# Perceiver layer: the first tile of the experts' stage in another order

## The chip, the cores and the metric

The kernel runs on one core of a Trainium2 chip. The metric is the device time of one execution in microseconds (us). Engines are named as in the profile: PE (TensorE, matmuls), PEld (its weight loads), DVE (VectorE), ACT (ScalarE), POOL (GpSimd, which also issues the indirect DMAs) and SP (SyncE, which issues the other DMAs in the order of its program).

## What is computed

`x` has 1024 rows of 256 numbers. Three residual layers follow one another; the third, a mixture of 8 experts, is the one that the change is in.

```python
x = x + _L0_xattn_ref(_layernorm(x), ctx_1024, ...)   # cross attention over 16 x 1601 context rows
x = x + _L0_attn_ref(_layernorm(x), ...)              # causal self attention, 16 heads
x = x + _L0_ffn_ref(_layernorm(x), ...)               # 8 experts, each row goes to its best 2

# _L0_ffn_ref(x, ...), E = 8 experts, H = 256, F = 512, K = 2
gout = x @ Wgate + bgate
topv, topi = jax.lax.top_k(gout, K)
combine = sum(one_hot(topi, E) * softmax(topv)[..., None], axis=-2)
z = (x @ W1[e] + b1[e]) * (x @ W2[e] + b2[e])
g = z @ Wg[e] + bg[e]
o = g * sigmoid(g) * (z @ Wl[e] + bl[e])
y = o @ W3[e] + b3[e]
result = sum over e of combine[:, e] * y
```

## The kernel before

The program runs the stages one behind the other: cross attention, self attention, `route` (the third layer norm, the two best experts of each row, and the place of each row in a list sorted by expert), and `experts`. A barrier stands between the stages. The work of this case is all in `experts`, which begins some 1420 us into the span.

**Tiles.** The sorted list is cut into 15 tiles of 256 rows, and each tile belongs to one expert. POOL writes the normalised rows to their places in a scratch tensor in HBM, `XG` (`routed_scratch` in the profile), by 16 indirect DMAs (L1839), and each later tile reads its 256 rows from there. Tile 0 does not wait for that: PE gathers its rows by 16 matmuls with a matrix of zeros and ones (L1945). A semaphore `sent` counts the 16 scatters.

**One tile.** All matmuls run three times over a high and a low part of both operands (`three_passes`, L145 to L147). ACT makes the high part of a matrix (`high`, `wh`, L1984) and DVE the low part (`low`, `wl`, L2050). The weights of an expert come in four pieces, numbered in the code: piece 0 is W1 with W2 (1 MB), piece 1 is Wg (1 MB), piece 2 is Wl (1 MB), piece 3 is W3 (0.5 MB). The raw buffer `wr` exists once, so SP issues piece n of a tile when the low part of piece n of the tile before is made (`w_low[n]`); `wh` and `wl` exist twice. For a tile, PE does:

- `first`: 4 transposes of the rows into `pt`, from which ACT makes `xh` (L1958) and DVE `xl` (L2042);
- `products`: 48 matmuls into `pp`; ACT adds a bias (`x1`, L1997), DVE multiplies the two products (`z`, L2058), and `z` is split by ACT (`zh`, L1967) and DVE (`zl`, L2066);
- `gate`: 96 matmuls into `pp`; ACT makes `tanh` and `g` (L2021, L2023), DVE `u` and `o` (L2074, L2078), and `o` is split again (L1975, L2087);
- `outputs`: 24 matmuls into `py`, which DVE and ACT turn into `y` (L2107, L2011), and POOL adds to the output by two indirect DMAs (L1862).

**Order.** It is written out by hand: on every engine `tiles` calls `step(-1)`, `step(0)`, `step(1)` and so on, and step i holds on PE `products(i + 1)`, `outputs(i - 1)`, `first(i + 2)`, `gate(i)`. So before the change PE does, at the start: the gather of tile 0, products(0), first(1), products(1), first(2), gate(0), products(2), outputs(0), first(3), gate(1), ... . On SP, step(-1) begins with the read of tile 1's rows (`tile_rows`, L1771), which waits until all 16 scatters are `sent`, and the loads of tile 1's weights stand behind it.

## Time and profile before

| | |
|---|---|
| median of 3 runs | 1774.45 us (1774.0 to 1775.4) |
| profiled execution | 1775.78 us |
| its span, first to last instruction | 1774.0 us |
| mean granted PE clock | 0.975 of full speed |
| PE busy | 1672.3 us, 94% of the span |
| PEld / DVE / ACT / POOL busy | 78% / 83% / 70% / 11% |

The page cuts the span into 40 slices of 44.35 us and gives the busy share of each in tenths. Slice 33 of the first row, with a 5, is the one from 1419 us on, in which the experts' stage starts:

```profile
PE   6899999999999999999999999999989549999995
DVE  6799999899999999899998999888546548888882
PEclk9999999999999999999999999999999869999997
```

PE is at 9 in nearly all slices, so what happens beside a busy PE costs nothing, and time is to be had where its digit is low. A timeline gives for each instruction (or run of equal ones) its start, its length and, in brackets, how long the engine was idle before it and what ended that.

### The profile page before, as it was taken

The numbers are of one execution on the slowest core, as the hardware profiler recorded it, in microseconds if no ns is written. First come the engines' busy times: TensorE is split into PE (matmuls) and PEld (weight loads), VectorE is DVE, ScalarE is ACT, GpSimd is POOL, SyncE is SP. The second block draws the span as 40 slices with busy tenths as digits, with TensorE's granted clock in tenths as the row PEclk, the third lists the DMA queues.
The fourth block names the chain that finished last, engine by engine and source line by source line (L and its number), as shares of the span: only waits on it lengthen the run. The fifth ranks groups of instructions, "written<-read, shape, count | busy, mean of one in ns | idle before, by whom it ended". The sixth has DMA issues, their size and how long they took to land. (4 is left out here: it accounts for less than half of the span.)

```text
span 1774.0 us, 32001 instructions
## 1 busy us (share of the span) xinstructions
PE 1672.3 (94%) x9230; PEld 1381.8 (78%) x9230; DVE 1471.5 (83%) x2944; ACT 1238.8 (70%) x2238; POOL 198.9 (11%) x190
## 2 busy tenths in 40 slices
PE   6899999999999999999999999999989549999995
PEld 4678888888888888888888888887556339999995
DVE  6799999899999999899998999888546548888882
ACT  4677877878778787777877877876425336777772
POOL 0000000000000000000000000004002251223222
PEclk9999999999999999999999999999999869999997
DMA  7822231222312222222222223011751067777751
GB/s 280 315 70 80 64 92 56 75 78 65 89 56 82 74 80 77 65 79 73 77 71 80 64 78 108 26 36 60 257 183 71 31 216 223 226 206 229 225 168 21
DMA packets 178722, 199.82 MB, mean 113 GB/s; under 512 B 23504, under 2 KB 138464, under 8 KB 178656
## 3 DMA queue, kind: packets, MB, share of 16 engines
q1 hardware_dynamic: 173568, 192.94, 34.8%
q0 software_dynamic: 5088, 6.07, 2.1%
q8 instruction: 34, 0.56, 0.1%
q14 instruction: 32, 0.26, 0.1%
HBM read 153.98 MB, written 44.99 MB: 112 GB/s over the span
## 5 line engine op out<-in xcount | busy, mean ns | idle before, releaser
L918 ACT ACTIVATE s<-score,rnow 128x512 f32<-128x512 f32 (+1 forms) x416 | 286.8, 689 | 248.5 <-PE score L147 244.3
L145 PE MATMUL score<-qsh,tl 128*128 128x512 f32 (+1 forms) x832 | 331.7, 399 | 7.2 <-DVE tl L995 5.7
L146 PE MATMUL score<-qsl,th 128*128 128x512 f32 (+1 forms) x832 | 326.3, 392 | 0.0
L145 PE MATMUL acc<-ph,cl 128*128 128x512 f32 (+1 forms) x832 | 324.7, 390 | 1.4 <-DVE pl L964 1.4
L147 PE MATMUL score<-qsh,th 128*128 128x512 f32 (+1 forms) x832 | 325.9, 392 | 0.0
L146 PE MATMUL acc<-pl,ch 128*128 128x512 f32 (+1 forms) x832 | 324.3, 390 | 0.0
L147 PE MATMUL acc<-ph,ch 128*128 128x512 f32 (+1 forms) x832 | 324.1, 390 | 0.0
L958 DVE TENSOR_TENSOR s<-s,misc 128x512 f32<-128x512 f32 (+1 forms) x416 | 281.2, 676 | 9.3 <-PE misc L869 8.0
L964 DVE TENSOR_TENSOR pl<-s,ph 128x512 fp32r<-128x512 f32 (+1 forms) x416 | 286.0, 688 | 2.1 <-ACT ph L896 1.9
L896 ACT ACTIVATE ph<-s 128x512 fp32r<-128x512 f32 (+1 forms) x416 | 259.1, 623 | 6.3 <-PE acc L147 6.1
L901 ACT ACTIVATE s<-s 128x512 f32<-128x512 f32 (+1 forms) x416 | 258.5, 621 | 2.4 <-DVE s L958 2.4
L976 DVE TENSOR_TENSOR top<-top,s 128x512 f32<-128x512 f32 (+1 forms) x352 | 240.1, 682 | 6.0 <-ACT s L918 5.8
L145 PEld LDWEIGHTS acc<-ph,cl 128*128 128x128 f32 (+1 forms) x832 | 156.2, 188 | 38.8 <-issue 2.3
L145 PEld LDWEIGHTS score<-qsh,tl 128*128 128x128 f32 (+1 forms) x832 | 153.7, 185 | 41.6 <-POOL cl L788 5.4
L147 PEld LDWEIGHTS score<-qsh,th 128*128 128x128 f32 (+1 forms) x832 | 153.5, 184 | 37.3
L146 PEld LDWEIGHTS acc<-pl,ch 128*128 128x128 f32 (+1 forms) x832 | 156.3, 188 | 33.0
L147 PEld LDWEIGHTS acc<-ph,ch 128*128 128x128 f32 (+1 forms) x832 | 156.2, 188 | 32.8
L146 PEld LDWEIGHTS score<-qsl,th 128*128 128x128 f32 (+1 forms) x832 | 153.8, 185 | 34.4
L226 POOL TENSOR_TENSOR rstd<-ve,halfpow 128x13 f32<-128x13 f32 x16 | 38.9, 2429 | 1031.0 <-DVE ve L222 1031.0
L2050 DVE TENSOR_TENSOR wl<-wr,wh 128x2048 fp32r<-128x2048 f32 (+1 forms) x60 | 120.0, 2020 | 20.0 <-ACT wh L1984 20.0
L145 PE MATMUL pp<-e_zh,wl 128*128 128x256 f32 x480 | 134.0, 279 | 0.0
L146 PE MATMUL pp<-e_zl,wh 128*128 128x256 f32 x480 | 132.9, 277 | 0.0
(251 smaller groups left out, 2910.1 us busy)
## 6 DMA issues: line engine op xcount, KB each, us to landing
raw<-in_ctx_in SPq DMA_DIRECT2D x192, 128.0 KB, 2.1
turned<-in_turned_in SPq DMA_DIRECT2D x48, 512.0 KB, 3.7
wr<-in_W SPq DMA_DIRECT2D x45, 512.0 KB, 5.3
queries_scratch<-stage SPq DMA_DIRECT2D x32, 512.0 KB, 3.8
qr<-queries_scratch SPq DMA_DIRECT2D x64, 256.0 KB, 3.5
outputs_scratch<-o SPq DMA_DIRECT2D x64, 256.0 KB, 2.9
at<-outputs_scratch SPq DMA_DIRECT2D x16, 1024.0 KB, 8.1
wr<-in_Wg SPq DMA_DIRECT2D x15, 1024.0 KB, 7.1
```

The source lines that it names most:

```text
L145: pe.matmul(out, wl, mh, start=first, stop=False, **more)
L146: pe.matmul(out, wh, ml, start=False, stop=False, **more)
L147: return pe.matmul(out, wh, mh, start=False, stop=last, **more)
L226: pool.tensor_tensor(self.rstd[:, :], self.ve[:, :], halfpow[:, 0:KT], ALU.pow).then_inc(c_rstd, 1)
L896: act.activation(ph[0:n, ring(t), :], s[0:n, u, t, :], ACT.Copy).then_inc(p_high, 1)
L901: act.activation(s[0:n, u, t, :], s[0:n, u, t, :], ACT.Exp, scale=SCALE).then_inc(expd, 1)
L918: act.activation(s[0:n, u, t, :], score[0:n, slot(0, u, t) % 2, :], ACT.Copy, scale=rnow[0:n, t:t + 1]).then_inc(copied, 1)
L958: v.tensor_tensor(s[0:n, u, t, :], s[0:n, u, t, :], misc[0:n, u], ALU.subtract).then_inc(shifted, 1)
L964: v.tensor_tensor(pl[0:n, ring(t), :], s[0:n, u, t, :], ph[0:n, ring(t), :].bitcast(F32), ALU.subtract).then_inc(p_low, 1)
L976: v.tensor_tensor(top[0:n, :], top[0:n, :], s[0:n, u, t, :], ALU.max).then_inc(maxed, 1)
L2050: v.tensor_tensor(wl[:, b, parts[n]], wr[:, parts[n]], wh[:, b, parts[n]].bitcast(F32), ALU.subtract).then_inc(w_low[n], 1)
```

## The change

All of it is in `experts`, in the part before tile 2.

- PE: the gate matmuls of tile 0 stand between products(0) and first(1) (`first_gate`), no longer behind first(2). They do all of Wg first, which needs only piece 1, and then all of Wl. For this the waits on `pp` are placed anew.
- ACT: in step(-1), before products(0) is worked off, only piece 1 of tile 0 is split; pieces 2 and 3 and piece 0 of tile 1 come behind tile 0's `zh`, then tanh and g of tile 0, then `xh` of tile 1.
- DVE: the low part of piece 1 stands ahead of the first product, those of pieces 2 and 3 and of tile 1's piece 0 behind `zl`; then u and o of tile 0; then `xl` of tile 1.
- On ACT and DVE the loop over tanh, g, u and o is moved as it stands into a function `gates(i, b)`, which step(-1) calls for tile 0 and step(1) and later steps call for their own tile.
- `o` of each tile lies in `res_x`, rows 2 to 5, in place of `xw`. DVE no longer waits for `sent` before it writes `o`, and waits for `stored` (the copy of `res_x` to the output) there.
- SP: the two bias loads of tile 0 stand behind its W1 and W2; tile 1's biases, W1, W2 and Wg stand ahead of the read of its rows, and so ahead of the wait for `sent`.
- POOL: `halfg` of tile 0 is made behind the 8th scatter, not behind the 16th.

```diff
--- before.py
+++ after.py
@@ -1690,9 +1690,9 @@
         x1 = sb("e_x1", [P, 2, MT], F32)
         z = sb("e_z", [P, FC, MT], F32)
 
-        assert MT == DIM and FC <= TT
+        assert MT == DIM and MT // P + FC <= TT
         xn = xw[:, :, 0:DIM]
-        o = xn[:, 0:FC, :]
+        o = res_x[:, MT // P:MT // P + FC, :]
         tags = sb("e_tags", [P, 2, MT // P, TAGS], F32)
         slot, near = sb("e_slot", [P, MT // P], F32), sb("e_near", [P, MT // P], F32)
         tile_step, is_first = sb("e_tile_step", [P, MT // P], F32), sb("e_is_first", [P, MT // P], F32)
@@ -1803,13 +1803,18 @@
                 def step(i, b, h):
                     if on(i + 1):
                         e1 = expert(i + 1)
-                        gate_biases(i + 1, 1 - b, e1)
+                        if not isinstance(i, int) or i >= 0:
+                            gate_biases(i + 1, 1 - b, e1)
                     if on(i + 2):
                         e = expert(i + 2)
-                        tile_rows(i + 2, b)
+                        early = isinstance(i, int) and i == -1
+                        if not early:
+                            tile_rows(i + 2, b)
                         first_biases(i + 2, b, e)
                         weights(i + 2, 0, e)
                         weights(i + 2, 1, e)
+                        if early:
+                            tile_rows(1, 1)
                     if on(i):
                         row_tags(i, b)
                     if on(i + 1):
@@ -1819,9 +1824,11 @@
                         weights(i + 2, 3, e)
 
                 e0 = expert(0)
-                for n in range(4):
+                weights(0, 0, e0)
+                first_biases(0, 0, e0)
+                gate_biases(0, 0, e0)
+                for n in range(1, 4):
                     weights(0, n, e0)
-                first_biases(0, 0, e0)
                 tiles(sp, step)
 
             @block.gpsimd
@@ -1834,10 +1841,18 @@
                           allow_small_or_imprecise_dtypes=True).then_inc(numbered, 1)
                 pool.wait_ge(point5_made, 2)
                 pool.wait_ge(numbered, 2)
+                def half_gate(i, b, h):
+                    pool.wait_ge(bg_in[1 - b], 16 * (h + 1 if b == 0 else h + 2))
+                    wait(pool, tanh_done, FC * (i - 1))
+                    pool.tensor_tensor(halfg[:, 1 - b], bias[:, 1 - b, 2 * FC:3 * FC], point5[:, :], ALU.mult
+                                       ).then_inc(b_half, 1)
+
                 for i in range(TT):
                     for k in range(TOP):
                         pool.indirect_dma_start(XG, bass.IndirectOffsetOnAxis(ap=place[:, k, i:i + 1], axis=0),
                                                 xw[:, i, :], None).then_inc(sent, 16)
+                    if i == 3:
+                        half_gate(0, 1, -1)
 
                 def weigh(i, b):
                     if not on(i):
@@ -1863,11 +1878,8 @@
                                                 None, compute_op=ALU.add).then_inc(landed[t], 16)
 
                 def step(i, b, h):
-                    if on(i + 1):
-                        pool.wait_ge(bg_in[1 - b], 16 * (h + 1 if b == 0 else h + 2))
-                        wait(pool, tanh_done, FC * i)
-                        pool.tensor_tensor(halfg[:, 1 - b], bias[:, 1 - b, 2 * FC:3 * FC], point5[:, :], ALU.mult
-                                           ).then_inc(b_half, 1)
+                    if on(i + 1) and i >= 0:
+                        half_gate(i + 1, b, h)
                     weigh(i, b)
                     scatter(i - 1, 1 - b)
 
@@ -1896,7 +1908,9 @@
                     for f in range(FC):
                         wait(pe, o_done, FC * (i - 2) + f + 1)
                         if isinstance(i, int) and i == 1:
-                            pe.wait_ge(z_done, f + 1)
+                            pe.wait_ge(o_done, f + 1)
+                        if isinstance(i, int) and i == 2:
+                            pe.wait_ge(z_done, FC + f + 1)
                         for k in range(2):
                             for c in range(DC):
                                 m = three_passes(pe, pp[:, f, k, :], w1(wh, b, k, c, f), w1(wl, b, k, c, f),
@@ -1932,12 +1946,27 @@
                                                  zh[:, b, c, :], zl[:, b, c, :], c == 0, c == FC - 1)
                         m.then_inc(g_made, 1)
 
+                def first_gate():
+
+                    for k in range(2):
+                        pe.wait_ge(w_low[1 + k], 1)
+                        if k == 0:
+                            pe.wait_ge(z_low, 2)
+                        for f in range(FC):
+                            for c in range(FC):
+                                m = three_passes(pe, pp[:, f, k, :], wgl(wh, 0, k, c, f), wgl(wl, 0, k, c, f),
+                                                 zh[:, 0, c, :], zl[:, 0, c, :], c == 0, c == FC - 1)
+                            if k == 1:
+                                m.then_inc(g_made, 1)
+
                 def step(i, b, h):
                     products(i + 1, 1 - b)
+                    if isinstance(i, int) and i == -1:
+                        first_gate()
                     outputs(i - 1, 1 - b)
                     first(i + 2, b, h + 1)
-                    gate(i, b)
-
+                    if not isinstance(i, int) or i != 0:
+                        gate(i, b)
 
                 for i in range(TT):
                     pe.wait_ge(hot_made, i + 1)
@@ -2000,9 +2029,15 @@
                                 high_z(i + 1, 1 - b, 0)
                     if after_first:
                         high(i + 1, 1 - b, 2)
-                    first(i + 2)
+                        first(i + 2)
                     high_z(i + 1, 1 - b, 1)
+                    if not after_first:
+                        high(0, 0, 2)
+                        high(0, 0, 3)
                     high(i + 2, b, 0)
+                    if not after_first:
+                        gates(0, 0)
+                        first(1)
                     if on(i - 1):
                         act.wait_ge(biased, i)
                         act.wait_ge(weighed, i)
@@ -2012,25 +2047,27 @@
                                            ).then_inc(scaled, 1)
                     if after_first:
                         high(i + 1, 1 - b, 3)
-                    if on(i):
...
                 high(0, 0, 0)
                 act.wait_ge(turned, 1)
                 act.activation(xh[:, 0, :], pt[:, 0, :], ACT.Copy).then_inc(x_half, 1)
                 act.activation(xh[:, 1, :], py[:, 0, :], ACT.Copy).then_inc(x_high, 1)
-                for n in range(1, 4):
-                    high(0, 0, n)
+                high(0, 0, 1)
                 tiles(act, step)
 
             @block.vector
@@ -2089,15 +2126,27 @@
 
                 def step(i, b, h):
                     low_o(i - 1, 1)
-                    product(i + 1, 1 - b, 0)
-                    low(i + 1, 1 - b, 1)
+                    if isinstance(i, int) and i == -1:
+                        low(0, 0, 1)
+                        product(0, 0, 0)
+                    else:
+                        product(i + 1, 1 - b, 0)
+                        low(i + 1, 1 - b, 1)
                     product(i + 1, 1 - b, 1)
                     product(i + 1, 1 - b, 2)
                     low_z(i + 1, 1 - b, 0)
                     product(i + 1, 1 - b, 3)
-                    low(i + 1, 1 - b, 2)
-                    first(i + 2)
+                    if not isinstance(i, int) or i >= 0:
+                        low(i + 1, 1 - b, 2)
+                        first(i + 2)
                     low_z(i + 1, 1 - b, 1)
+                    if isinstance(i, int) and i == -1:
+                        low(0, 0, 2)
+                        low(0, 0, 3)
+                        low(1, 1, 0)
+                        v.wait_ge(stored, 32)
+                        gates(0, 0)
+                        first(1)
                     if on(i - 1):
                         v.wait_ge(y_made, i)
                         v.wait_ge(b3_in[1 - b], 16 * (h + 1 if b == 1 else h))
@@ -2107,8 +2156,9 @@
                         v.scalar_tensor_tensor(out=y0[:, :, :], in0=py[:, :, :], scalar=0.5,
                                                in1=y_bias[:, 1 - b, :].unsqueeze(1).broadcast_to([P, MT // P, DIM]),
                                                op0=ALU.mult, op1=ALU.add).then_inc(biased, 1)
-                    low(i + 2, b, 0)
-                    low(i + 1, 1 - b, 3)
+                    if not isinstance(i, int) or i >= 0:
+                        low(i + 2, b, 0)
+                        low(i + 1, 1 - b, 3)
                     if on(i):
                         v.wait_ge(tags_in[b], 16 * (h + 1))
                         if isinstance(i, int) and i == 0:
@@ -2119,8 +2169,10 @@
                         for t in range(MT // P):
                             wait(v, landed[t], 16 * (i - 1))
                         v.tensor_tensor(row[:, b, :], tags[:, b, :, 0], near[:, :], ALU.max).then_inc(indexed, 1)
-                    if isinstance(i, int) and i == 0:
-                        v.wait_ge(sent, 16 * TT * TOP)
+                    if not isinstance(i, int) or i > 0:
+                        gates(i, b)
+
+                def gates(i, b):
                     for f in range(FC):
                         gated(i, b, f)
                         if f == 2:
```

DVE, from the low part of tile 0's rows on. Before (`wl` of 128x2048 is, in this order, piece 1 and piece 2 of tile 0 and piece 0 of tile 1; `wl` of 128x1024 is piece 3):

```order
L2141 TENSOR_TENSOR e_xl<-py,e_xh 128x256
L2058 SCALAR_TENSOR_TENSOR e_z<-pp,e_bias,e_x 128x256
L2050 TENSOR_TENSOR wl<-wr,wh 128x2048
L2058 SCALAR_TENSOR_TENSOR e_z<-pp,e_bias,e_x 128x256 x2
L2066 TENSOR_TENSOR e_zl<-e_z,e_zh 128x512
L2058 SCALAR_TENSOR_TENSOR e_z<-pp,e_bias,e_x 128x256
L2050 TENSOR_TENSOR wl<-wr,wh 128x2048
L2042 TENSOR_TENSOR e_xl<-pt,e_xh 128x512
L2066 TENSOR_TENSOR e_zl<-e_z,e_zh 128x512
L2050 TENSOR_TENSOR wl<-wr,wh 128x2048
L2050 TENSOR_TENSOR wl<-wr,wh 128x1024
```

and now (in the changed file `wl` is L2087, `e_z` L2095, `e_zl` L2103, `e_u` L2111, `e_xl` of later tiles L2079):

```order
L2193 TENSOR_TENSOR e_xl<-py,e_xh 128x256
L2087 TENSOR_TENSOR wl<-wr,wh 128x2048
L2095 SCALAR_TENSOR_TENSOR e_z<-pp,e_bias,e_x 128x256 x3
L2103 TENSOR_TENSOR e_zl<-e_z,e_zh 128x512
L2095 SCALAR_TENSOR_TENSOR e_z<-pp,e_bias,e_x 128x256
L2103 TENSOR_TENSOR e_zl<-e_z,e_zh 128x512
L2087 TENSOR_TENSOR wl<-wr,wh 128x2048
L2087 TENSOR_TENSOR wl<-wr,wh 128x1024
L2087 TENSOR_TENSOR wl<-wr,wh 128x2048
L2111 SCALAR_TENSOR_TENSOR e_u<-e_tanh,e_g 128x256
L2115 SCALAR_TENSOR_TENSOR res_x<-pp,e_bias,e_u 128x256
L2111 SCALAR_TENSOR_TENSOR e_u<-e_tanh,e_g 128x256
```

Piece 1 has moved ahead of all four products, three `wl` in a row stand behind `e_zl`, and the `u` and `o` of tile 0's gate follow them, ahead of `e_xl` of tile 1.

ACT, from the second half of tile 0's `e_xh` on. Before:

```order
L2031 ACTIVATE e_xh<-py 128x256
L1984 ACTIVATE wh<-wr 128x2048 x2
L1984 ACTIVATE wh<-wr 128x1024
L1997 ACTIVATE e_x<-pp,e_bias 128x256 x3
L1967 ACTIVATE e_zh<-e_z 128x512
L1997 ACTIVATE e_x<-pp,e_bias 128x256
L1958 ACTIVATE e_xh<-pt 128x512
L1967 ACTIVATE e_zh<-e_z 128x512
L1984 ACTIVATE wh<-wr 128x2048 x2
```

and now:

```order
L2069 ACTIVATE e_xh<-py 128x256
L2013 ACTIVATE wh<-wr 128x2048
L2026 ACTIVATE e_x<-pp,e_bias 128x256 x3
L1996 ACTIVATE e_zh<-e_z 128x512
L2026 ACTIVATE e_x<-pp,e_bias 128x256
L1996 ACTIVATE e_zh<-e_z 128x512
L2013 ACTIVATE wh<-wr 128x2048
L2013 ACTIVATE wh<-wr 128x1024
L2013 ACTIVATE wh<-wr 128x2048
L2059 ACTIVATE e_tanh<-pp,e_halfg 128x256
L2061 ACTIVATE e_g<-pp,e_bias 128x256
L2059 ACTIVATE e_tanh<-pp,e_halfg 128x256
```

Two of the three splits that stood ahead of the first `e_x` have moved behind `e_zh`, and tile 0's tanh and g follow at once.

SP, from tile 0's W1 and W2 on, to tile 1's Wl. Before (ISA rows are register work of a DMA; `TENSOR_LOAD owner` reads the expert's number):

```order
L1781 ISA
L1781 DMA e_bias<-in_Bias 128x8
L1765 TENSOR_LOAD owner
L1765 ISA x2
L1771 DMA e_xg<-routed_scratch 128x2x256
L1776 ISA
L1776 DMA e_bias<-in_Bias 128x8
L1790 ISA
L1790 DMA wr<-in_W 128x2x512 x2
L1790 ISA
L1790 DMA wr<-in_Wg 128x4x512
L1801 ISA
```

and now:

```order
L1765 TENSOR_LOAD owner
L1765 ISA x2
L1765 TENSOR_LOAD owner
L1765 ISA x2
L1776 ISA
L1776 DMA e_bias<-in_Bias 128x8
L1790 ISA
L1790 DMA wr<-in_W 128x2x512 x2
L1790 ISA
L1790 DMA wr<-in_Wg 128x4x512
L1771 DMA e_xg<-routed_scratch 128x2x256
L1801 ISA
```

The read of the rows, `e_xg<-routed_scratch`, which waits for `sent`, stood ahead of tile 1's biases, W1, W2 and Wg, and stands behind them.

## Rows read from the trace of the kernel before

**Rows 1.** Timeline, PE: start us, length us, instruction, count, idle before and its releaser.

```profile
1257.58 4.99 PE L1068 MATMUL pv<-at,raw 128*64 128x512 f32 x16 [2.62 <-PEq L732]
...
1432.50 0.38 PE L145 MATMUL pp<-e_xh,wl 128*128 128x256 f32 x1 [1.74 <-DVE e_xl L2141]
...
1451.97 1.12 PE L1888 MATMUL pt<-ident,e_xg 128*128 128x128 f32 x4 [13.55 <-DMA e_xg<-routed_scratch]
...
1460.14 0.55 PE L145 MATMUL pp<-e_xh,wl 128*128 128x256 f32 x1 [7.05 <-issue]
...
1468.00 0.60 PE L1888 MATMUL pt<-ident,e_xg 128*128 128x128 f32 x4
...
1468.36 0.37 PE L145 MATMUL pp<-e_zh,wl 128*128 128x256 f32 x1
...
1479.35 0.28 PE L145 MATMUL pp<-e_xh,wl 128*128 128x256 f32 x1
```

**Rows 2.** Waits of PE from 1480 us to the end: total us, times, longest.

```profile
PE py L145 <- DVE e_ol L2087: 6.9, 2, 3.6
```

**Rows 3.** Timeline, ACT, same columns, start of the experts' stage.

```profile
1432.59 1.92 ACT L1984 ACTIVATE wh<-wr 128x2048 fp32r<-128x2048 f32 x1 [1.13 <-DMA wr<-in_Wg]
...
1435.22 2.92 ACT L1984 ACTIVATE wh<-wr 128x2048 fp32r<-128x2048 f32 x2 [0.72 <-DMA wr<-in_Wl]
...
1438.05 0.82 ACT L1997 ACTIVATE e_x<-pp,e_bias 128x256 f32<-128x256 f32 x2
...
1441.65 0.63 ACT L1967 ACTIVATE e_zh<-e_z 128x512 fp32r<-128x512 f32 x1 [2.06 <-DVE e_z L2058]
...
1468.58 1.91 ACT L1984 ACTIVATE wh<-wr 128x2048 fp32r<-128x2048 f32 x1
```

**Rows 4.** Timeline, DVE, same columns, start of the experts' stage.

```profile
1438.94 2.28 DVE L2050 TENSOR_TENSOR wl<-wr,wh 128x2048 fp32r<-128x2048 f32 x1
...
1441.13 0.87 DVE L2058 SCALAR_TENSOR_TENSOR e_z<-pp,e_bias,e_x 128x256 f32<-128x256 f32 x2
...
1453.76 0.69 DVE L2042 TENSOR_TENSOR e_xl<-pt,e_xh 128x512 fp32r<-128x512 f32 x1 [8.16 <-ACT e_xh L1958]
...
1473.93 3.42 DVE L2050 TENSOR_TENSOR wl<-wr,wh 128x2048 fp32r<-128x2048 f32 x2
...
1481.09 0.48 DVE L2078 SCALAR_TENSOR_TENSOR xw<-pp,e_bias,e_u 128x256 f32<-128x256 f32 x1
```

**Rows 5.** Granted clock: stretch, its us, busy us of each engine, PEclk, DMA.

```profile
1255.00:1256.90 1.90, 0.00 (x0) 0.00 (x0) 0.23 (x1) 1.02 (x1) 0.00 (x0) 1.00 0.71 153
...
1257.00:1260.30 3.30, 2.73 (x8) 1.01 (x10) 1.21 (x1) 1.06 (x1) 0.00 (x0) 0.50 0.90 255
...
1430.80:1432.50 1.70, 0.00 (x0) 0.00 (x0) 1.65 (x3) 0.66 (x2) 1.70 (x1) 1.00 1.06 409
...
1438.30:1441.20 2.90, 0.12 (x2) 0.00 (x0) 2.66 (x3) 1.04 (x3) 2.60 (x2) 1.00 0.23 82
...
1460.20:1465.00 4.80, 4.80 (x23) 4.80 (x24) 2.39 (x3) 0.68 (x2) 0.00 (x0) 0.50 0.72 238
```

**Rows 6.** Timeline, POOL, start of the experts' stage.

```profile
1421.33 1.42 POOL L1839 DMA_INDIRECT routed_scratch<-xw,place  x1 [0.97 <-POOL e_near L1833]
...
1439.25 2.81 POOL L1839 DMA_INDIRECT routed_scratch<-xw,place  x1 [0.30 <-issue]
...
1446.73 0.96 POOL L1839 DMA_INDIRECT routed_scratch<-xw,place  x1 [0.30 <-issue]
```

**Rows 7.** Timeline, SP, DMA issues, start of the experts' stage.

```profile
1449.19 0.39 SPq L1771 DMA_DIRECT2D e_xg<-routed_scratch  x1
...
1450.28 0.90 SPq L1790 DMA_DIRECT2D wr<-in_W  x2
...
1464.40 0.89 SPq L1790 DMA_DIRECT2D wr<-in_W  x2
```

**Rows 8.** The page, DMA issues: count, KB each, median us from issue to landing.

```profile
wr<-in_W SPq DMA_DIRECT2D x45, 512.0 KB, 5.3
```

25 lines of the change are left out of this document (14 added, 11 removed).

## The prediction

> **What bounds the kernel now.** I read the page's 40 slices first: PE is busy nearly everywhere except in the slices around 1420 us, where the experts' stage starts. Then the timeline of PE there [rows 1]. After products(0), which end at 1438.4 (1451.97 less 13.55), PE stands for 13.55 us until tile 1's rows arrive (1451.97) and, after their transposes, for 7.05 us until products(1) can start (1460.14). From 1468.36 it does gate(0), and products(2) start at 1479.35; from there on PE has one instruction behind the other, and waits twice up to the end, 6.9 us in all, with no tile left behind it to work on [rows 2]. So what counts is one number, the start of products(2): PE's order from there on is the same in both kernels. Gate(0), 10.99 us (1468.36 to 1479.35), is work for which the 13.55 us hole has room, if its inputs are there.
>
> Then I read who releases those waits: SP issues the read of tile 1's rows at 1449.19, when the last scatter has landed, and W1 and W2 of tile 1 only behind it, at 1450.28 [rows 7]. POOL's last scatter starts at 1446.73 [rows 6]. ACT splits Wg of tile 0 from 1432.59 and Wl and W3 from 1435.22, and only at 1438.05 turns to products(0) [rows 3]; DVE makes the low part of Wg from 1438.94 [rows 4].
>
> **Step 1, when gate(0) can start.** Tile 0's rows, W1, W2 and their splits are as before, so products(0) start at 1432.50. Wg is issued behind two small bias loads. The DMA engines are full there, so I put its arrival 0.4 us later (between 0 and 0.8): ACT from 1433.0 to 1434.9 (1.92), DVE to 1437.2 (2.28) [rows 3, 4]. Then the products, by rows of the same forms: `z` 0.48, `x1` 0.41, `zh` 0.63, `x1` 0.41, `z` 0.48, `zh` 0.63, `zl` 0.69, with six hand-overs of 0.05 that is 4.0 us, so `zl` is ready at 1441.2 [rows 3, 4]. Taking the 2.92 us of Wl and W3 off ACT costs nothing: Wl is split from 1440.4 and its low part is ready at 1444.7, while PE is in Wg until 1446.7 at the earliest.
>
> **Step 2, the clock.** Between 1438.4 and 1441.2 PE is idle for 2.8 us. The clock was at its upper level (2.4 GHz) until 1441.2 in this very hole and at the lower (1.2 GHz) after. After another idle stretch of 2.62 us it had fallen 2.0 us after the last matmul, and was up again at 1260.4, 2.8 us after PE resumed at 1257.58; after 1.7 us idle it stayed up [rows 1, 5]. A fall is the likelier case. Its price is half the time spent low: 1.4 us by that row, and 2.2 us by products(1), which took 7.86 us (1460.14 to 1468.00) against some 5.7 for products(0) (1432.50 to 1438.4, less 0.2 of the last one's tail) [rows 1, 5]. I take 1.8: gate(0) ends at 1441.2 + 10.99 + 1.8 = 1454.0 (bounds 1452.2 and 1454.4).
>
> **Step 3, products(1).** Two things must be there. First, DVE has to finish tile 0's `o` ahead of `xl` of tile 1, as the order now stands: in the old place `o` ended at 1481.57, 2.2 us behind the gate's last matmul, and `xl` adds 0.69 [rows 1, 4]: 1454.0 + 2.9 = 1456.9. Second, tile 1's rows. From the issue of their read (1449.19) to the end of `xl` (1454.45) it took 5.3 us [rows 4, 7]. The issue waits for the last scatter, and this moves. A scatter takes POOL 0.96 us at a pitch of 1.27; where it starts while DVE subtracts two SBUF operands it ends 0.84 us behind DVE: 1439.25 + 2.81 = 1442.06, with DVE done at 1438.94 + 2.28 = 1441.22 [rows 4, 6]. Fifteen pitches of 1.27 are 19 us, and from the first scatter (1421.33) to the last it took 25.4, so 6.4 us are such stalls. Now DVE has Wl, W3 and tile 1's W1/W2 in a row there, 2.28 + 1.14 + 2.28 = 5.7 us from 1442.4 on, and `halfg` costs POOL 0.5. Walking the scatters along this gives a last start at 1448.9 and the read of the rows at 1451.3 (1449.2 if only one scatter is caught, 1452.9 if none gets in between the three), so `xl` at 1456.6. Both paths meet at about 1456.9.
>
> The stall is where a page speaks. The Trainium skill, SBUF — State Buffer, section "Who interferes with whom", says that a VectorE operation with two inputs in SBUF and a GpSimd operation that reads SBUF exclude each other for a whole instruction, whichever starts first. By that rule, the trace agrees on 1439.25, and three subtractions that leave no gap would be the late end of my walk.
>
> **Step 4, products(2), the new wait.** Gate(0) used to lie between products(1) and products(2), and behind it ACT and DVE prepared tile 2. This cover is gone. In the old trace products(1) start at 1460.14 and the low part of tile 2's W1/W2 is made from 1473.93 to 1476.2, 16.1 us later, 3.1 us before PE asked for it; the chain in front of it runs through the last `x1`, Wl of tile 1 on ACT (1468.58), its low part, `xl`, `zl` [rows 1 to 4]. It hangs on the end of products(1), which were 2.2 us slowed by the clock; at full clock it is 13.9 us. So products(2) can start at 1456.9 + 13.9 = 1470.8. PE stands in front of products(1) for about 2.5 us with four transposes in it; an even chance of the lower clock there, at 1.4, adds 0.7: 1471.5. In front of products(2) it is idle for some 8 us, so they start at the lower clock, at a price of 2.2.
>
> Tile 2's weights come in time: their issues end some 5.7 us behind the rows of tile 1 (1464.40 is as far into the old step), at 1457, and land in 5.3 us, at 1462.5; ACT asks for them at about 1466 [rows 7, 8].
>
> **The rest at nothing.** Tile 1's W1, W2 and Wg are issued 10 to 18 us earlier, beside the scatters; they are 2 MB, have until 1443.5 (W1/W2) and 1456 (Wg), and free the queue later. `o` in another tensor is the same instruction. The wait for `stored` is for a copy that `route` issues, before this stage begins; the wait for `sent` that is gone stood behind the low parts of 1473.93, long after `sent`. If W1/W2 of tile 1 came late they would hold tanh and u of tile 0, since they stand ahead of them; they are issued at 1432 and have 11 us.
>
> **The sum.** Products(2) behave as if started at 1471.5 + 2.2 = 1473.7, against 1479.35: 5.65 us gained. Profiled time 1775.78 - 5.65 = 1770.1. The three timed runs have a median of 1774.45, 1.3 below that execution, so the forecast is 1774.45 - 5.65 = 1768.8.
>
> **Rivals.**
> - *The short chain.* The clock holds in front of gate(0) and products(1), and the scatters slip through: gate(0) ends 1452.2, products(1) 1455.1, products(2) 1469.0, and with 1.4 for the clock 1470.4: 9 us gained, 1765.5. For it: the clock held to 1441.2, the very moment gate(0) starts. Against it: 2.62 us sufficed elsewhere [rows 1, 5].
> - *The scatters become the bound.* Rows at 1452.9, and the 2 MB of tile 1's weights beside them add 1 us to their landing: `xl` at 1459.2. PE has then been idle 5 us, products(1) run slow, the chain is 16.1: 1475.3 + 2.2 = 1477.5: 1.9 us gained, 1772.6. For it: 6.4 us of stalls already. Against it: POOL needs only one gap of DVE per scatter.
> - *Nothing is won.* Tile 2's W1/W2 land late, as they stand behind Wl and W3 of tile 1 in one queue and all three must wait for the rows' issue: three times the usual landing, 15.9 us, is 1472.9, with 1.92 and 2.28 for the split 1477.2, with the clock's 2.2 it is 1479.4: the old start, 1774.5. For it: the queue is as full as the scatters leave it. Against it: no such landing in the page's median of 5.3 [rows 8].
> - *Slower: the clock stays down.* PE's work comes in three bursts with holes between. Without any clock loss products(2) would start at 1469.0, a lead of 10.4 us. A matmul costs 0.21 us at the lower level (23 in 4.80 us) and 0.114 at the upper (96 in 10.99) [rows 1, 5], so from 110 half-clock matmuls out of 192 on, the change loses. All of them slow: gate(0) ends 1461.3, products(1) 1464.2, products(2) 1480.3 + 4.5: 5.4 us lost, 1779.9. Against it: from 1460.14 the clock was back within 5 us.
>
> **Chances.** Forecast 0.55 (its own range 1766.5 to 1771), short chain 0.18, scatters 0.15, nothing won 0.06, clock down 0.06. The range for 8 in 10 reaches from near the short chain to the scatters' case: 1764.8 to 1772.8. About 0.2%, 3.5 us, is what a measurement can tell from no change, so faster means under 1770.9: nearly all of the forecast, the short chain and a third of the scatters' case, 0.77. Within 0.2%: 0.16, from the rest of the scatters' case and most of nothing won. Slower: 0.07.
>
> **What would show it.** Right if PE starts gate(0)'s first matmul near 1441, has no wait over 3 us before products(1), waits some 8 us in front of products(2) with DVE's low part of tile 2's W1/W2 as the releaser, and starts these near 1471. Step 1 is wrong if gate(0) starts after 1443; step 2 if the clock of its first 4 us is at the upper level throughout; step 3 if tile 1's rows are read before 1449.5 or after 1453; step 4 if products(2) start less than 12 or more than 17 us behind products(1). The forecast as a whole is wrong if PE shows new waits behind products(2).

## The result, and the profile after

The changed kernel takes 1768.5 us (median of 5 runs, 1767.7 to 1771.4) where the kernel before takes 1774.5 (5 runs, 1773.8 to 1779.1): ratio 0.9966, 95% interval 0.9950 to 0.9982. It was forecast at 1768.8. Measured anew beside other kernels on another occasion, the same pair gave 1770.95 against 1775.98, ratio 0.9962 (0.9947 to 0.9976). A ratio, here and below, is an estimate of its own from all the runs and not exactly the quotient of the two medians (that of this second pair is 0.9972). The profiled execution took 1770.48 us, its span 1768.7 us, the mean granted clock is 0.978.

Three rows of the page, in 40 slices of 44.2 us:

```profile
PE   6899999999999999999999999999898668999995
DVE  6799999899998999989998999978545667888882
PEclk9899999999999999999999999999998888999998
```

The stage starts in slice 33. On PE that slice was a 4 (the description ahead of the prediction calls it the one with the 5; the 5 is its neighbour, slice 32) and is a 6 now, and slice 34 went from 9 to 8: idle time has gone from the one and some has come into the other. The timeline of PE shows what lies there (start, length, instruction, count, and in brackets the idle time before with its releaser):

```profile
1434.91 0.38 PE L145 MATMUL pp<-e_xh,wl 128*128 128x256 f32 x1 [2.32 <-DVE e_xl L2193]
...
1444.80 0.36 PE L145 MATMUL pp<-e_zh,wl 128*128 128x256 f32 x1 [2.56 <-DVE e_zl L2103]
...
1455.78 0.60 PE L1900 MATMUL pt<-ident,e_xg 128*128 128x128 f32 x4
...
1458.54 0.38 PE L145 MATMUL pp<-e_xh,wl 128*128 128x256 f32 x1 [2.16 <-DVE e_xl L2079]
...
1472.46 0.55 PE L145 MATMUL pp<-e_xh,wl 128*128 128x256 f32 x1 [7.76 <-issue]
```

The rows are, in this order, the first matmul of products(0), that of gate(0), tile 1's transposes, products(1) and products(2). The hole of 13.55 us in front of tile 1's transposes [rows 1] has gone: gate(0) lies in it. The wait of 7.05 us in front of products(1) is now 2.16. New is a hole of 7.76 us in front of products(2), where there was none.

The windows show the clock. The columns are the stretch, its length, the busy time of PE, PEld, DVE, ACT and POOL in it, and as the third from the end the granted clock (1.00 is 2.4 GHz, 0.50 is 1.2 GHz), then the DMA share and GB/s:

```profile
1434.90:1436.20 1.30, 1.29 (x11) 1.29 (x12) 0.05 (x1) 1.22 (x1) 1.11 (x3) 1.00 1.04 407
1436.25:1439.50 3.25, 3.25 (x17) 3.25 (x16) 2.59 (x2) 0.64 (x2) 2.72 (x2) 0.50 1.07 374
1444.80:1455.70 10.90, 10.90 (x96) 10.90 (x97) 7.67 (x8) 6.45 (x10) 3.54 (x2) 1.00 0.45 134
1458.60:1464.00 5.40, 5.40 (x48) 5.40 (x48) 3.27 (x4) 2.09 (x5) 2.03 (x1) 1.00 0.84 293
1472.50:1477.00 4.50, 4.50 (x21) 4.50 (x22) 2.83 (x6) 0.68 (x2) 0.96 (x3) 0.50 0.62 191
```

It was at its lower level in products(0), at its upper level for all of gate(0) and products(1), and low at the start of products(2).

**One scale for all kernels.** The stage begins at slightly different times, in code that the change does not touch: between 1418.6 and 1423.5 us into the span over 13 traces. So the times below are counted from the stage's first instruction on DVE (`e_u<-spots`), in us; this also takes out the scatter of what lies ahead of the stage. "Rows read" is SP's issue of the read of tile 1's rows; the others are the first matmul of each group. The start of outputs(0) says best what a kernel has won, since it holds the price of the clock in products(2) too, and behind it all kernels but one run alike: the rest of the stage took 287.4 to 289.4 us. The exception is `z_early_fill`, with 294.8 us, on which more below. Each row is one trace; the two traces of the kernel after differ by 1.0 us at outputs(0) and by 1.8 at products(2), so smaller differences between kernels say little.

| kernel | rows read | gate(0) | products(1) | products(2) | outputs(0) |
|---|---|---|---|---|---|
| before | 29.2 | 48.4 | 40.2 | 59.4 | 64.8 |
| after | 29.4 | 23.0 | 36.8 | 50.7 | 58.5 |
| after, traced again | 26.3 | 22.8 | 36.9 | 52.5 | 59.5 |
| weights early (`x_sp`) | 29.0 | 45.8 | 38.2 | 56.8 | 62.2 |
| weights and splits early (`x_split`) | 29.3 | 42.2 | 34.5 | 53.2 | 58.6 |
| after, weights late (`x_late`) | 29.9 | 21.2 | 46.4 | 62.9 | 71.3 |
| after, old order in gate(0) (`x_plain`) | 27.8 | 25.5 | 41.2 | 56.7 | 63.6 |
| after, filled (`y_fill`) | 30.2 | 21.2 | 35.1 | 49.7 | 55.4 |
| `y_first` | 31.2 | 21.0 | 36.4 | 49.6 | 57.9 |
| `y_first_fill` | 29.9 | 21.0 | 34.8 | 49.7 | 57.8 |
| `z_early` | 33.9 | 23.3 | 38.9 | 49.9 | 58.0 |
| `z_early_fill` | 32.0 | 21.0 | 37.3 | 49.3 | 54.9 |
| `x_split_fill` | 28.5 | 40.1 | 34.2 | 51.1 | 56.5 |

On this scale the change brings outputs(0) forward by 6.3 us in one trace and by 5.3 in the other, 5.8 in the mean, where 5.65 was forecast. In the profiled execution the span shrank by only 5.3 (1774.0 less 1768.7), because its stage began 1.8 us later; from the stage's start to the end it was 7.1 shorter.

The rows of DVE and POOL that answer to [rows 4] and [rows 6], and SP's to [rows 7], of the kernel after:

```profile
1445.76 5.63 DVE L2087 TENSOR_TENSOR wl<-wr,wh 128x2048 fp32r<-128x2048 f32 x3 [1.11 <-ACT wh L2013]
...
1457.40 0.48 DVE L2115 SCALAR_TENSOR_TENSOR res_x<-pp,e_bias,e_u 128x256 f32<-128x256 f32 x1
...
1457.80 0.68 DVE L2079 TENSOR_TENSOR e_xl<-pt,e_xh 128x512 fp32r<-128x512 f32 x1
...
1466.67 2.29 DVE L2087 TENSOR_TENSOR wl<-wr,wh 128x2048 fp32r<-128x2048 f32 x1 [1.07 <-ACT wh L2013]
...
1470.08 3.42 DVE L2087 TENSOR_TENSOR wl<-wr,wh 128x2048 fp32r<-128x2048 f32 x2
```

```profile
1445.03 0.96 POOL L1852 DMA_INDIRECT routed_scratch<-xw,place  x1 [0.30 <-issue]
...
1446.30 2.58 POOL L1852 DMA_INDIRECT routed_scratch<-xw,place  x1 [0.30 <-issue]
```

```profile
1434.36 0.89 SPq L1790 DMA_DIRECT2D wr<-in_W  x2
...
1451.14 0.38 SPq L1771 DMA_DIRECT2D e_xg<-routed_scratch  x1
...
1456.14 1.16 SPq L1790 DMA_DIRECT2D wr<-in_W  x2
```

On DVE: three `wl` in a row (Wl, W3 of tile 0, W1/W2 of tile 1), the last `o` of tile 0 at 1457.40, `xl` of tile 1 right behind it at 1457.80, the low part of tile 1's Wl, at 1466.67, and then that of tile 2's W1/W2 as the first of the pair from 1470.08 (2.28 of its 3.42 us). At its end, 1472.36, products(2) start, 1472.46; the profile itself names no releaser there (`issue`). On POOL: the last scatter, from 1446.30, is stretched from 0.96 to 2.58 us by the first of the three subtractions. On SP: tile 1's W1 and W2 are issued at 1434.36, ahead of the rows (1451.14), tile 2's at 1456.14.

### The profile page after: what moved, and what is told of

It reads as the page before. It is cut to its first block and busy times, and to the rows that moved or that the text cites. A ratio compares the mean times of both kernels' runs of the same rounds, so it can differ in the third digit from the quotient of the medians.

```text
span 1768.7 us, 32004 instructions
## 1 busy us (share of the span) xinstructions
PE 1675.7 (95%) x9230; PEld 1384.2 (78%) x9230; DVE 1472.7 (83%) x2944; ACT 1238.5 (70%) x2238; POOL 196.3 (11%) x190
## 3 DMA queue, kind: packets, MB, share of 16 engines
q1 hardware_dynamic: 173568, 192.94, 35.1%
## 5 line engine op out<-in xcount | busy, mean ns | idle before, releaser
L964 DVE TENSOR_TENSOR pl<-s,ph 128x512 fp32r<-128x512 f32 (+1 forms) x416 | 287.4, 691 | 2.0 <-ACT ph L896 1.8
L147 PEld LDWEIGHTS score<-qsh,th 128*128 128x128 f32 (+1 forms) x832 | 153.5, 184 | 37.3
L146 PEld LDWEIGHTS score<-qsl,th 128*128 128x128 f32 (+1 forms) x832 | 153.9, 185 | 34.4
L226 POOL TENSOR_TENSOR rstd<-ve,halfpow 128x13 f32<-128x13 f32 x16 | 38.9, 2428 | 1033.4 <-DVE ve L222 1033.4
L2087 DVE TENSOR_TENSOR wl<-wr,wh 128x2048 fp32r<-128x2048 f32 (+1 forms) x60 | 119.9, 2020 | 20.2 <-ACT wh L2013 20.2
```

The source lines that it names most:

```text
L146: pe.matmul(out, wh, ml, start=False, stop=False, **more)
L147: return pe.matmul(out, wh, mh, start=False, stop=last, **more)
L226: pool.tensor_tensor(self.rstd[:, :], self.ve[:, :], halfpow[:, 0:KT], ALU.pow).then_inc(c_rstd, 1)
L964: v.tensor_tensor(pl[0:n, ring(t), :], s[0:n, u, t, :], ph[0:n, ring(t), :].bitcast(F32), ALU.subtract).then_inc(p_low, 1)
L2087: v.tensor_tensor(wl[:, b, parts[n]], wr[:, parts[n]], wh[:, b, parts[n]].bitcast(F32), ALU.subtract).then_inc(w_low[n], 1)
```

## Experiments

They were measured in three groups, the `x_` kernels but `x_split_fill`, the `y_` kernels with `after_again`, and the `z_` kernels with `x_split_fill`, each group beside the kernel before on its own chip. A ratio is to that kernel, with a 95% interval; kernels of different groups are compared by their ratios. The first three pull the change apart, the next ones try its rivals, the last ones look for what it leaves on the table.

**Weights ahead of the wait, alone (`x_sp`).** The kernel before, with the main piece of SP's part of the change (tile 0's bias loads stay where they were):

```diff
-                        tile_rows(i + 2, b)
+                        early = isinstance(i, int) and i == -1
+                        if not early:
+                            tile_rows(i + 2, b)
                         first_biases(i + 2, b, e)
                         weights(i + 2, 0, e)
                         weights(i + 2, 1, e)
+                        if early:
+                            tile_rows(1, 1)
```

> The kernel before, with one part of the change alone: SP issues tile 1's W1, W2 and Wg ahead of the wait for the scatters. My account (what counts is when products(2) start, and each part moves it): tile 1's piece 0 is then split right behind xl and zl, DVE is done at about 1457.3 and products(1) start there, 2.8 us earlier than 1460.14; gate(0) and products(2) follow without a hole: about 1771.7 us. Rival A, the gain is gate(0) in the hole and nothing else: 1774.4. Rival B, the gain is the weights' early issue: 1768.5.

Outputs(0) started 2.6 us earlier than before. The timed runs can't tell that from nothing: 1773.75 us, ratio 0.9994 (0.9982 to 1.0007). The account expected 1771.7, its rival A 1774.4, and the runs lie nearer to the rival: products(1) came 1.9 us earlier, not 2.8. So a part of the gain belongs to SP's order, by the trace, and less than half.

**Weights and splits early, gate(0) in its old place (`x_split`).** `x_sp`, and on ACT and DVE the split of tile 1's W1/W2 ahead of tile 1's rows (ACT's shown; on DVE the low parts of W3 and of `z` go ahead as well):

```diff
                         high(i + 1, 1 - b, 2)
-                    first(i + 2)
+                        first(i + 2)
                     high_z(i + 1, 1 - b, 1)
                     high(i + 2, b, 0)
+                    if not after_first:
+                        first(1)
```

> As x_sp, and ACT and DVE split tile 1's piece 0 ahead of its xh and xl; gate(0) stays in its old place behind products(1). My account: products(1) start when xl is ready, 1454.5, 5.6 us earlier than before, at the lower clock as before; tile 2's piece 0 is ready at 1454.5 + 16.1 = 1470.6 and gate(0) ends at 1473.8, so products(2) start 5.6 earlier without a hole: 1768.9 us, that is nearly what the whole change gives, and moving the gate is worth only about 1 to 1.5 us more. Rival A (the gate in the hole is the gain): no better than 1773.

1769.7 us, ratio 0.9972 (0.9961 to 0.9983), and outputs(0) at 58.6: as early as in the whole change (58.5 and 59.5). PE of `x_split`, tile 1's transposes and products(1):

```profile
1454.14 1.12 PE L1892 MATMUL pt<-ident,e_xg 128*128 128x128 f32 x4 [13.75 <-DMA e_xg<-routed_scratch]
...
1456.67 0.58 PE L145 MATMUL pp<-e_xh,wl 128*128 128x256 f32 x1 [1.41 <-DVE e_xl L2048]
```

The hole of 13.75 us is still there in full, and yet the time is that of the whole change as far as the runs can tell: by the ratios the whole change is 1.1 and 1.8 us faster, which is inside their intervals. Gate(0) in the hole thus adds nothing that can be seen here (1 to 1.5 us were expected of it). It is the largest part of the edit, and what it fills in one place it opens in another: with gate(0) gone from between products(1) and products(2), PE stands there for 7.76 us in the whole change, until tile 2 is prepared.

**The change without SP's part (`x_late`).** The kernel after, with tile 1's weights behind the rows' read again:

```diff
-                        early = isinstance(i, int) and i == -1
-                        if not early:
-                            tile_rows(i + 2, b)
+                        tile_rows(i + 2, b)
...
-                        if early:
-                            tile_rows(1, 1)
```

> The changed kernel with SP's wait for the scatters back ahead of tile 1's biases, W1, W2 and Wg. My account: tile 1's piece 0 lands near 1458, and tanh, u and o of tile 0 stand behind its split on ACT and DVE, so products(1) start near 1466 instead of 1458.5, at the lower clock; products(2) near 1482 instead of 1472.5: 1778 us, slower than before the change. Rival A (the gate in the hole is the gain, the order on SP a detail): 1769 to 1771.

1781.9 us, ratio 1.0046 (1.0029 to 1.0062): slower than the kernel before, by 6.5 us at outputs(0), as expected, and by more than expected: on the scale of the table products(1) came at 46.4 (expected 44.2) and products(2) at 62.9 (expected 60.2). PE of `x_late` at products(1) and products(2), then DVE:

```profile
1465.94 0.58 PE L145 MATMUL pp<-e_xh,wl 128*128 128x256 f32 x1 [12.01 <-DVE e_xl L2075]
...
1482.50 0.55 PE L145 MATMUL pp<-e_xh,wl 128*128 128x256 f32 x1 [7.70 <-issue]
```

```profile
1458.92 2.29 DVE L2083 TENSOR_TENSOR wl<-wr,wh 128x2048 fp32r<-128x2048 f32 x1 [13.80 <-ACT wh L2009]
...
1465.20 0.68 DVE L2075 TENSOR_TENSOR e_xl<-pt,e_xh 128x512 fp32r<-128x512 f32 x1
```

Gate(0) is where the change puts it (21.2), but the low part of tile 1's W1/W2 starts only at 1458.92, and tanh, `u` and `o` of tile 0 stand behind it on ACT and DVE, so `xl` comes at 1465.20 and products(1) wait 12.01 us. The gate's move needs the weights' move; the weights' move does not need the gate's.

**Both matrices of gate(0) for each `f`, as elsewhere (`x_plain`).** The kernel after, with:

```diff
-                    for k in range(2):
-                        pe.wait_ge(w_low[1 + k], 1)
...
-                            if k == 1:
-                                m.then_inc(g_made, 1)
+                    pe.wait_ge(w_low[1], 1)
+                    pe.wait_ge(w_low[2], 1)
+                    pe.wait_ge(z_low, 2)
+                    for f in range(FC):
+                        for k in range(2):
...
+                        m.then_inc(g_made, 1)
```

> The changed kernel with tile 0's gate in the usual order, both matrices for each quarter of the columns, so that it waits for the low part of Wl too. My account: gate(0) starts when that is ready, 1448.1 instead of 1444.8, and all that follows shifts by 3.2 us, and the longer hole lets the clock fall, up to 2 us more: 1771.7 to 1773.7. Rival, products(1) are bound by the scatters and not by the gate: 1769.

1773.6 us, ratio 1.0002 (0.9988 to 1.0017). Outputs(0) start 4.1 to 5.1 us later than in the kernel after; 3.2 to 5.2 were expected. The first matmul of gate(0):

```profile
1446.73 0.55 PE L145 MATMUL pp<-e_zh,wl 128*128 128x256 f32 x1 [6.59 <-DVE wl L2086]
```

It waits 6.59 us for the low part of Wl, although Wg has been there. Without Wg done whole first, the whole gain is gone.

**The kernel after again (`after_again`).**

> The changed kernel once more, unchanged, to see how far its own trace moves. If the clock's falls and rises lie at other places of the program from run to run, products(0), gate(0) or products(1) run at the lower clock in another measure than before (then 3 us of products(0) and 4.7 us of products(2)), and the span moves by 1 to 3 us with them: 1767.5 to 1771.5. If the places are fixed by what PE does, the same rows come again.

Ratio 0.9962 (0.9947 to 0.9976). What differs in its trace is the clock above all (the scatters also ended earlier, the rows were read at 26.3, and nothing waited for them). Here it is in products(1) and in the hole ahead of products(2):

```profile
1461.00:1464.00 3.00, 3.00 (x16) 3.00 (x16) 2.36 (x2) 0.78 (x2) 0.00 (x0) 0.50 0.20 72
1472.00:1474.00 2.00, 0.00 (x0) 0.00 (x0) 2.00 (x3) 2.00 (x2) 0.00 (x0) 0.50 0.74 140
```

The clock fell in products(1), and products(2) started 15.6 us behind them, in place of 13.9. Between equal programs the clock falls in other places.

**The clock held up (`y_fill`).** The kernel after, with matmuls into a bank that nothing reads, in PE's holes; all work of the kernel is still done. 16 stand ahead of products(0), 10 ahead of gate(0), 12 ahead of products(1), 58 ahead of products(2):

```diff
+                def fill(n, b):
+                    for j in range(n):
+                        pe.matmul(idle[:, :], wh[:, b, 0:P], wh[:, b, 0:MT], start=True, stop=True)
```

> The changed kernel with 96 matmuls of no use, whose result nobody reads, in PE's four holes of the stage: 16 ahead of products(0), 10 ahead of gate(0), 12 ahead of products(1) and 58 ahead of products(2). My account: the holes stay as long, as ACT and DVE set them, but the clock stays up, which gives back 1.6 us in products(0) and 2.2 us in products(2): 1765 to 1767 us. Rival, the clock costs nothing, since the chain over ACT and DVE sets each start: 1768.5. Should the clock be down when the 58 start, they take 12 us and delay products(2) by 5: 1773.

1765.9 us, ratio 0.9938 (0.9925 to 0.9951), the fastest of all kernels here. PE at products(2), and the windows of products(0) and products(2):

```profile
1470.95 0.35 PE L145 MATMUL pp<-e_xh,wl 128*128 128x256 f32 x1 [0.85 <-issue]
```

```profile
1434.20:1439.70 5.50, 5.47 (x48) 5.47 (x49) 3.71 (x5) 2.79 (x5) 4.46 (x5) 1.00 1.05 381
1470.90:1476.60 5.70, 5.65 (x48) 5.68 (x49) 5.28 (x8) 2.66 (x6) 1.16 (x4) 1.00 0.60 172
```

The clock never falls in the stage once it has risen. Products(0) take 5.5 us and products(2) 5.7, against 7.85 in the kernel after; outputs(0) start 3.1 and 4.1 us earlier than in its two traces. That is what the clock cost the change in these traces; by the ratios it is 4.3 us, with an interval that reaches down to about 1. In this kernel products(2) wait for something else in part: ACT found tile 2's W1 and W2 not yet landed.

```profile
1466.61 4.66 ACT L2026 ACTIVATE wh<-wr 128x2048 fp32r<-128x2048 f32 x3 [1.13 <-DMA wr<-in_W]
```

**Tile 2's W1/W2 split ahead of tile 1's Wl (`y_first`).** The new wait in front of products(2) is for DVE's low part of tile 2's W1/W2, which stands behind the low part of tile 1's Wl. The kernel after, with both swapped on ACT and DVE (ACT's shown):

```diff
-                    if after_first:
+                    if ahead:
+                        high(2, 0, 0)
+                        first(2)
+                    elif after_first:
                         high(i + 1, 1 - b, 2)
                         first(i + 2)
                     high_z(i + 1, 1 - b, 1)
...
-                    high(i + 2, b, 0)
+                    if ahead:
+                        high(1, 1, 2)
+                    else:
+                        high(i + 2, b, 0)
```

> The changed kernel with, in step(0) on ACT and DVE, tile 2's piece 0 and xh, xl ahead of tile 1's piece 2. My account (the new wait ahead of products(2) is the chain through Wl of tile 1): tile 2's piece 0 has landed by 1464, ACT splits it from 1464.8, DVE until 1469.0, xl until 1469.6; products(2) start at 1469.7 instead of 1472.5: 1765.7 us. Rival, tile 2's piece 0 itself lands late (issued at 1456.1 to 1457.3, behind Wl and W3 of tile 1): no gain, 1768.5.

1767.9 us, ratio 0.9954 (0.9941 to 0.9967), which the interval does not part from the kernel after. Products(2) started at 49.6, 1.1 us earlier than in the first trace of the kernel after and 2.9 earlier than in the second. ACT of `y_first`, the last bias of the products and the split:

```profile
1462.52 0.46 ACT L2026 ACTIVATE e_x<-pp,e_bias 128x256 f32<-128x256 f32 x1
...
1465.03 1.91 ACT L2013 ACTIVATE wh<-wr 128x2048 fp32r<-128x2048 f32 x1 [2.06 <-DMA wr<-in_W]
```

ACT waits 2.06 us for the DMA: tile 2's W1 and W2 were issued at 1456.54 and landed at 1465.0, 8.5 us later, behind tile 1's Wl and W3 in the queue. This is the wait of the rival "nothing is won", which is real, but lay hidden behind the Wl split. With the holes filled as well (`y_first_fill`, 32 matmuls ahead of products(2)):

> Both: tile 2's piece 0 ahead, and the useless matmuls in the holes, 32 of them in the last, shorter one. If the two gains are of different kinds they add: 2.8 and 2 to 3.8 us, 1762 to 1764. If filling only helped because the last hole is long (7.8 us), it adds under 1 us to y_first.

1768.6 us, ratio 0.9960 (0.9947 to 0.9972); 1762 to 1764 were expected. 32 matmuls were too few: 4.68 us of idle time were left behind them, the clock fell in front of products(2) as ever, and outputs(0) came at 57.8. But the start of products(2) did not depend on them. ACT of `y_first_fill`, at the split of tile 2's W1/W2:

```profile
1463.38 1.91 ACT L2026 ACTIVATE wh<-wr 128x2048 fp32r<-128x2048 f32 x1 [3.78 <-DMA wr<-in_W]
```

Counted from the stage's start, tile 2's W1 and W2 landed at 44.7 (`y_first`), 44.8 (`y_first_fill`) and 45.4 (`y_fill`), and products(2) started at 49.6, 49.7 and 49.7, although products(1) started between 34.8 and 36.4. Once the other waits are shorter, this landing sets the start of products(2), and an earlier products(1) wins nothing.

**All of tile 1's weights ahead of the rows (`z_early`).** `y_first`, and on SP:

```diff
                         if early:
+                            weights(1, 2, e)
+                            weights(1, 3, e)
                             tile_rows(1, 1)
...
-                    if on(i + 2):
+                    if on(i + 2) and not (isinstance(i, int) and i == -1):
                         weights(i + 2, 2, e)
                         weights(i + 2, 3, e)
```

> As y_first, and SP issues tile 1's Wl and W3 ahead of the wait for the scatters too, so that nothing but the read of the rows stands behind it and tile 2's W1 and W2 follow soon. In y_first they landed 8.5 us behind their issue at 1456.5 and ACT waited 2.1 us for them. My account: they are issued some 2 us earlier and with the queue empty land 2 to 3 us earlier, ACT splits them right behind the last x1, and products(2) start 11.2 us behind products(1) instead of 13.2 in y_first and 13.9 in the changed kernel; outputs(0) start near 56 us behind the stage's start instead of 57.9: 2.5 us under the changed kernel. Rival, the landing is set by the 16 DMA engines being full: as y_first.

1768.7 us, ratio 0.9957 (0.9943 to 0.9970). Products(2) did come 11.1 us behind products(1), as expected (11.2), but products(1) came 2.1 us late. POOL's last long scatter and SP's issues:

```profile
1445.37 2.58 POOL L1854 DMA_INDIRECT routed_scratch<-xw,place  x1 [0.30 <-issue]
...
1447.14 0.37 SPq L1790 DMA_DIRECT2D wr<-in_Wl  x1
...
1454.52 0.38 SPq L1771 DMA_DIRECT2D e_xg<-routed_scratch  x1
```

The last scatter ended at 1447.95 on POOL, and the rows' read, which waits for its landing, was issued 6.6 us later, at 1454.52. In the kernel before these are 1.5 us apart, after 2.3. The 1.5 MB of Wl and W3, issued from 1447.14 on, go beside the scatters' last packets; with other work in PE's holes, in `z_early_fill`, it was 3.5 us. PE waits 0.77 us for the rows (the first of these rows), and then for `xl`:

```profile
1457.37 0.66 PE L1902 MATMUL pt<-ident,e_xg 128*128 128x128 f32 x4 [0.77 <-DMA e_xg<-routed_scratch]
...
1459.44 0.38 PE L145 MATMUL pp<-e_xh,wl 128*128 128x256 f32 x1 [1.41 <-DVE e_xl L2088]
...
1470.52 0.58 PE L145 MATMUL pp<-e_xh,wl 128*128 128x256 f32 x1 [4.91 <-DVE e_xl L2088]
```

It looks as if the late rows had made products(1) late. DVE shows that they did so by little:

```profile
1458.07 0.48 DVE L2124 SCALAR_TENSOR_TENSOR res_x<-pp,e_bias,e_u 128x256 f32<-128x256 f32 x1
1458.69 0.69 DVE L2088 TENSOR_TENSOR e_xl<-pt,e_xh 128x512 fp32r<-128x512 f32 x1
```

Tile 0's last `o` started at 37.5 from the stage's start, 1.9 us later than in the kernel after (35.6), and `xl` 0.6 us behind it, where the kernel after has 0.4. So 0.2 us of the 2.1 are the rows' and 1.9 are gate(0)'s: in this trace the clock fell in products(0) and again in gate(0).

```profile
1434.97:1438.30 3.33, 3.33 (x18) 3.33 (x17) 2.69 (x2) 1.00 (x2) 3.03 (x2) 0.50 1.07 372
1445.20:1448.50 3.30, 3.30 (x18) 3.30 (x17) 3.30 (x3) 2.33 (x2) 2.58 (x1) 0.50 0.38 64
```

Of the 2.8 us that the shorter chain won (11.1 against 13.9), 2.1 are given back in this way. With the holes filled (`z_early_fill`):

> As z_early, with the useless matmuls in the holes (16, 10, 12 and 42). The clock stays up, so products(0) and products(2) take 5.5 us each: outputs(0) start near 53.5 us behind the stage's start, against 55.4 in y_fill: about 1764 us, the fastest so far. Rival, the fill and the order do not add, as in y_first_fill: no better than z_early.

1771.6 us, ratio 0.9975 (0.9962 to 0.9987). Here the late rows do hold products(1): PE waits 2.16 us for them, the last `o` started at 34.0, and `xl`, which could have followed at 34.4, at 36.1. The clock fell in that wait. DVE:

```profile
1457.14 0.69 DVE L2101 TENSOR_TENSOR e_xl<-pt,e_xh 128x512 fp32r<-128x512 f32 x1 [1.58 <-ACT e_xh L2002]
```

Outputs(0) started at 54.9 (53.5 were expected), the earliest of all, and still the kernel is slower than `y_fill`: tile 3's transposes wait for their rows.

```profile
1482.17 1.12 PE L1903 MATMUL pt<-ident,e_xg 128*128 128x128 f32 x4 [3.34 <-DMA e_xg<-routed_scratch]
```

Products(3) came at 75.1 against 69.6 in `y_fill`: the 3.34 us, and 2.2 more in gate(1), which then started at the lower clock. A lead at outputs(0) counts only if nothing behind it waits.

**The gate's place with the clock taken out (`x_split_fill`).** `x_split`, with 16 matmuls ahead of products(0) and 110 in the hole of 13.75 us:

> As x_split (gate(0) in its old place, tile 1's weights early), with 16 useless matmuls ahead of products(0) and 110 in the 13.8 us hole behind them, so that the clock is up when products(1) start. My account: products(1) take 5.5 instead of 7.3 us, and no other hole follows, so outputs(0) start near 56.9 us behind the stage's start instead of 58.6. Against y_fill (55.4) that is what gate(0) in the hole is worth once the clock is taken out: 1.5 us. Rival, gate(0) in the hole is worth nothing: 55.4 here too.

1770.9 us, ratio 0.9965 (0.9950 to 0.9981). The clock never fell, and outputs(0) started at 56.5, against 55.4 in `y_fill`: with the clock up in both, gate(0) in the hole is worth 1.1 us in the traces. The timed runs say more: the ratios, 0.9965 and 0.9938, are 4.8 us apart, with intervals that together leave 1 to 8 us. The two kernels belong to different groups and have different numbers of filling matmuls, so what gate(0) in the hole is worth with the clock up stays open between these figures. The matmuls themselves brought outputs(0) of `x_split` 2.1 us forward in the traces, which the timed runs can't tell from nothing (0.9965 against 0.9972).

## Why the prediction was right

**What counts** was the start of products(2) with the clock's price on top, and it held: 6.3 and 5.3 us by the traces, 5.9 and 5.0 by the medians (6.0 and 6.7 by the ratios), where the sum was 5.65. No wait of PE came up behind products(2).

**Step 1 was 1.7 us off.** Counted from the stage's start, gate(0) was forecast at 21.2 and came at 23.0 and 22.8. The cause is in the clock row of products(0): after 2.32 us of idle time PE resumed, and 1.3 us later the clock was at the lower level for 3.3 us (in the second trace after 2.08 us, 1.7 us later, for 3.2 us); W1 and W2 also landed 0.9 and 0.7 late, which made products(0) 0.6 and 0.4 late. Where the clock stayed up in products(0), gate(0) came at 21.2 (`x_late`), 21.0 (`y_first`) and 21.2 (`y_fill`), so the rest of the step was right. The prediction's sign that this step would be wrong, a start after 1443, did show in the profile's own time (1444.80); 1.8 of the 3.6 us from 1441.2 are the later start of the stage.

**Step 2 had the right sum with its parts in another place.** It charged 1.8 us for a lower clock in gate(0), which ran at the upper level throughout: the loss had been taken in products(0). Gate(0) was forecast to end at 34.0 and ended at 34.0 and 34.2. The prediction's own sign that this step would be wrong, a clock at the upper level in the gate's first 4 us, did show. Where products(0) had kept the clock, gate(0) did lose it, as forecast: it took 12.6 us in `x_late` and 12.7 in `y_first`, in place of 10.98. In `z_early` both lost it. Gate(0) of `y_first`:

```profile
1441.50:1444.90 3.40, 3.40 (x17) 3.40 (x17) 2.60 (x2) 3.40 (x3) 2.88 (x2) 0.51 0.82 311
```

That the sum held is partly luck, since where the clock falls is not the program's alone.

**Step 3 was right by one of its two paths.** Products(1) were forecast at 36.9 and came at 36.8 and 36.9, released by `xl`, which stands right behind tile 0's last `o`. The other path, the scatters, ended earlier than forecast: the rows were read at 29.4 and 26.3, not at 31.3. This follows from step 1. The three subtractions were put at 22.4 and started at 24.0, and by then 15 of the 16 scatters had gone, so that one was left to be held: it ended at 1448.88, 0.84 behind the first subtraction's 1445.76 + 2.28, the lag of [rows 6]. (In the other trace the last one started 0.03 us behind the first subtraction and took 0.96, as one alone.) The sign for this step, rows read before 1449.5, stands at 29.5 on the scale of the table, and both traces are below it. Where step 1 went as forecast, the walk held too. POOL of `y_fill`, whose DVE made the three subtractions from 1443.47 to 1449.10:

```profile
1444.00 2.60 POOL L1853 DMA_INDIRECT routed_scratch<-xw,place  x1 [0.30 <-issue]
1446.90 3.03 POOL L1853 DMA_INDIRECT routed_scratch<-xw,place  x1 [0.30 <-issue]
```

Both scatters that were left are held, to 0.85 and 0.83 us behind a subtraction, and one of them gets in between two that stand back to back; the rows were read at 30.2, in `y_first` at 31.2. The rule of the Trainium skill, SBUF — State Buffer, "Who interferes with whom", that such a pair exclude each other for a whole instruction, fits the scatters that were held. It does not fit the one in the second trace of the kernel after: that scatter was not held, and the three subtractions took 5.69 us, only 0.06 more than 5.63. The same stands in the trace of `x_plain`. That the scatters' path did not end last made its error cost nothing.

**Step 4 was right.** Products(2) came 13.9 us behind products(1) with the clock up and 15.6 with it down; the forecast was 13.9 with 0.7 for an even chance. The price of the clock in products(2) was put at 2.2; they took 7.85 and 7.05 us against 5.44 in the kernel before, 2.4 and 1.6 more. The wait in front of them was put at some 8 us and is 7.76 and 7.70.

**What the prediction did not say** is which part earns the gain. It told the story of a hole into which the gate goes. The runs say otherwise: `x_split` has all of the gain with the gate in its old place, `x_late` has the gate moved and loses. The gain comes from tile 1's W1/W2 being loaded and split while the scatters run. Step 4 held the reason why the gate's move brings so little (the cover that gate(0) gave to tile 2's preparation is gone); it was booked as a correction to the gate's gain, and it takes nearly all of that gain.

Of the rivals, "nothing is won" named a real wait that lay behind another (tile 2's W1 and W2 landed 8.5 to 10.0 us behind their issue, where it feared 15.9); "the scatters become the bound" came true in `z_early_fill` only; the short chain is what `y_fill` shows, with products(1) at its 35.1 and products(2) at 49.7, where it had 49.0; the clock cost up to 4 us, far from the whole of the slower case.
